# Causal masks of the last attention: from TensorE products to VectorE operations

## The edit

The masks on TensorE are gone. In the first round, VectorE's maximum of a tile with masked keys becomes one operation that adds a table (`hide`) to the scores, writes them back and takes the maximum. In the second round the scores stay unmasked; after the exponentials of a group one VectorE operation (`cover`) takes the minimum of the 128 diagonal queries of its four heads (128x512) and a table (`show`) that is 0 where the key is hidden and 3e38 elsewhere. `add_up` waits for it. `cover` of a group stands in VectorE's sequence at the second head of the next group. VectorE waits for the tables at the start, TensorE no longer does.

```diff
--- before.py
+++ after.py
@@ -2213,7 +2213,8 @@
         acc_out = [sem(f"acc_out{i}") for i in range(2)]
         identb = io["sb_identb"]
         if causal:
-            mask = sb("mask", [P, 2 * HALVES, P], BF16)
+            hide = sb("hide", [P, CH], BF16)
+            show, shown = sb("show", [P, HALVES, P], BF16), sem("shown")
         STORES = 2 * GH * 16
 
         def head_of(n):
@@ -2235,7 +2236,7 @@
                                          ).then_inc(acc_out[it % 2], 16)
 
                 if causal:
-                    load(sp, mask_in, [(mask[:, :, :], io["mask"])])
+                    load(sp, mask_in, [(hide[:, :], io["hide"]), (show[:, :, :], io["show"])])
                 stacks.load(sp, 1)
                 router.sync_store(sp)
                 for hg in range(2, NG):
@@ -2296,10 +2297,6 @@
                     q0 = qc * CH + qt * P
                     mm = pe.matmul(slot[:, 0:k1 - k0], qst[0:ROWS, h, q0:q0 + P], kst[0:ROWS, h, k0:k1],
                                    start=True, stop=True)
-                    edge = qt * STEP
-                    if causal and k0 <= edge < k1:
-                        mm = pe.matmul(slot[:, edge - k0:edge - k0 + STEP], identb[:, :], mask[:, 0:HALVES, :],
-                                       start=False, stop=True, skip_group_check=True)
                     mm.then_inc(ring.filled, 1)
 
                 def scores(it, g, hh):
@@ -2313,14 +2310,14 @@
                     slot = score[:, n % NSC, :]
                     mm = pe.matmul(slot[:, 0:CH - lo], kst[:, h, g * P:(g + 1) * P], qst[:, h, qc * CH + lo:(qc + 1) * CH],
                                    start=True, stop=True)
-                    if causal:
-                        mm = pe.matmul(slot[:, 0:P], identb[:, :], mask[:, HALVES + g % HALVES, :],
-                                       start=False, stop=True, skip_group_check=True)
                     mm.then_inc(score_mm, 1)
 
                 def add_up(it, g):
                     h0 = it % NG * GH
-                    pe.wait_ge(prob_ready, (it * KT + g + 1) * GH)
+                    if causal:
+                        pe.wait_ge(shown, it * KT + g + 1)
+                    else:
+                        pe.wait_ge(prob_ready, (it * KT + g + 1) * GH)
                     if g == 0 and it > 0:
                         pe.wait_ge(acc_read, it)
                     elif g == 0:
@@ -2332,8 +2329,6 @@
                                        start=(g == 0), stop=(g == KT - 1), skip_group_check=True)
                     mm.then_inc(av_mm, 1)
 
-                if causal:
-                    pe.wait_ge(mask_in, 16)
                 pe.wait_ge(stacks.ones_in, 16)
                 for e in order:
                     if e[0] == "find":
@@ -2388,13 +2383,26 @@
                     qt, half, k0, k1 = tile
                     if tile == tiles[0] and n >= GH:
                         dve.wait_ge(max_ready, n - GH + 1)
-                    dve.tensor_reduce(mx[:, hh, qt, half:half + 1], slot[:, 0:k1 - k0], AX.X,
-                                      ALU.max).then_inc(ring.emptied, 1)
+                    if causal and k0 <= qt * STEP < k1:
+                        dve.tensor_tensor_reduce(out=slot[:, 0:k1 - k0], in0=slot[:, 0:k1 - k0],
+                                                 in1=hide[:, CH - (k1 - k0):CH], scale=1.0, scalar=-3e38, op0=ALU.add,
+                                                 op1=ALU.max, accum_out=mx[:, hh, qt, half:half + 1]
+                                                 ).then_inc(ring.emptied, 1)
+                    else:
+                        dve.tensor_reduce(mx[:, hh, qt, half:half + 1], slot[:, 0:k1 - k0], AX.X,
+                                          ALU.max).then_inc(ring.emptied, 1)
                     if tile == tiles[-1]:
                         ring.wait_emptied(dve, entry)
                         if n >= GH:
                             dve.wait_ge(mparts_ready, n - GH + 1)
                         dve.tensor_reduce(mxf[:, hh, :], mx[:, hh, :, :], AX.X, ALU.max).then_inc(max_ready, 1)
+
+                def cover(it, g):
+
+                    dve.wait_ge(prob_ready, (it * KT + g + 1) * GH)
+                    own = prob[:, g % 2, :, lows[g]:lows[g] + P]
+                    dve.tensor_tensor(own, own, show[:, g % HALVES, :].unsqueeze(1).to_broadcast([P, GH, P]),
+                                      ALU.min).then_inc(shown, 1)
 
                 def divide(it, g):
 
@@ -2414,14 +2422,20 @@
 
                 dve.memset(mx[:, :, :, :], -3e38).then_inc(mx_set, 1)
                 dve.wait_ge(mx_set, 1)
+                if causal:
+                    dve.wait_ge(mask_in, 32)
                 for e in order:
                     if e[0] == "find":
                         take(e[1])
+                    elif e[0] == "score" and causal and e[3] == 1 and e[1:3] != (0, 0):
+                        cover(*divmod(e[1] * KT + e[2] - 1, KT))
                     elif e[0] == "gate":
                         side.vector(dve, ring, e[1])
                     elif e[0] == "weigh":
                         side.vector_sum(dve, e[1])
                     elif e[0] == "sum":
+                        if causal and e[1:] == (NPASS - 1, KT - 1):
+                            cover(*e[1:])
                         divide(*e[1:])
                 if chunks > 1:
 
@@ -2761,8 +2775,8 @@
     query = half * P + np.arange(P)
     key = np.arange(HALVES * P)
     late = np.where(key[:, None] > query[None, :], -BIG, 0.0)
-    o["mask"] = np.concatenate([late.T.reshape(P, HALVES, P), late.reshape(HALVES, P, P).transpose(1, 0, 2)],
-                               axis=1).astype(bf)
+    o["hide"] = np.concatenate([np.zeros((P, CH - HALVES * P)), late.T], axis=1).astype(bf)
+    o["show"] = np.where(late == 0, 3e38, 0.0).reshape(HALVES, P, P).transpose(1, 0, 2).astype(bf)
     o["trig_own"] = np.ascontiguousarray(trig.reshape(P, 2, QT, HALVES, P)[:, :, :, half, :].reshape(P, 2, TQ))
     return o
 
```

## The program it belongs to

```python
q = _gelu(jnp.concatenate([q_c, q_r], axis=-1)).reshape(b, s, H, HD).transpose(0, 2, 1, 3)
k = _gelu(jnp.concatenate([k_c, k_r], axis=-1)).reshape(b, s, H, HD).transpose(0, 2, 1, 3)
scores = jnp.einsum('bhqd,bhkd->bhqk', q, k) * scale
causal = jnp.triu(jnp.ones((s, s), dtype=bool), k=1)
scores = jnp.where(causal[None, None], -jnp.inf, scores)
attn = jax.nn.softmax(scores, axis=-1)
out = jnp.einsum('bhqk,bhkd->bhqd', attn, v)
...
return out @ wo + bo
```

## Where the time went without the edit

| what | value |
|---|---|
| median time of 3 runs | 1230.18 us (1229.06 to 1230.86) |
| span of the profiled execution, slowest core | 1242.4 us |
| TensorE, VectorE, ScalarE, GpSimd busy in it | 1057.0, 733.9, 494.3, 295.5 us |
| L2301, mask of the first round, 256 columns | x64, median 273 ns, first start 1036.6, last 1181.6 us |
| L2317, mask of the second round, 128 columns | x128, median 219 ns, first start 1089.0, last 1219.6 us |
| L2391 in 975 to 1190 us | 128x512: x64, 688 ns; 128x256: x32, 420 ns |
| L1728 (an expert's first VectorE product) in 1085 to 1185 us | x17, median 689 ns |
| granted TensorE clock 1085 to 1186 us | 1.00 of full |

### Profiler output for the unedited kernel

One profiled execution on the slowest core, in us unless ns is written; L12 is line 12 of the kernel. 1 busy time (PEld: TensorE's weight loads), 2 busy tenths in 40 slices (PEclk: granted clock), 3 DMA queues, 4 the chain that ended last, 5 costly groups with the idle time before them and its releaser, 6 DMA issues. The chain is left out here.

```text
span 1242.4 us, 12350 instructions; the slowest of 8 cores (1211.8 to 1242.4 us)
## 1 busy us (share of the span) xinstructions
PE 1057.0 (85%) x4002; PEld 430.0 (35%) x4002; DVE 733.9 (59%) x1122; ACT 494.3 (40%) x831; POOL 295.5 (24%) x409
## 2 busy tenths in 40 slices
PE   7685777689899999999998357999999676799995
PEld 4231222256334344434445112333332142344432
DVE  4688999957333333333333645888897174566633
ACT  5255343240322433343334014666666541144451
POOL 2246777550000000000000012233232010443421
PEclk9776777888888899999998556999999977899997
DMA  4301000030510000000002780000000056500000
GB/s 118 70 0 27 0 0 1 0 120 1 181 60 1 1 1 0 1 1 0 1 1 67 147 174 9 5 6 6 6 5 7 10 142 147 216 1 6 6 5 15
DMA packets 20840, 48.56 MB, mean 39 GB/s; under 512 B 8481, under 2 KB 11162, under 8 KB 18402
## 3 DMA queue, kind: packets, MB, share of 16 engines
q1 hardware_dynamic: 19240, 47.62, 14.6%
q0 software_dynamic: 1536, 0.16, 0.1%
HBM read 42.87 MB, written 3.16 MB: 37 GB/s over the span
## 5 line engine op out<-in xcount | busy, mean ns | idle before, releaser
L2391 DVE TENSOR_REDUCE a_mx<-a_ring 128x1 f32<-128x512 f32 x352 | 218.7, 660 | 73.7 <-PE a_ring L2297 58.0
L2357 ACT ACTIVATE a_prob<-a_score 128x512 f32<-128x512 f32 (+3 forms) x384 | 184.6, 546 | 121.4 <-PE a_score L2314 81.3
L1363 DVE TENSOR_TENSOR f_hid<-f_pw,f_sg 128x512 f32<-128x512 f32 x160 | 106.9, 689 | 208.6 <-PE f_pw L1211 106.4
L1304 ACT ACTIVATE f_sg<-f_pg 128x512 f32<-128x512 f32 x162 | 96.2, 597 | 200.8 <-PE f_pg L1251 200.7
L2297 PE MATMUL a_ring<-e_kst,e_qst 72*128 72x512 bf16 x352 | 139.1, 407 | 32.3 <-DMA e_qst<-scratch2q 18.7
L2314 PE MATMUL a_score<-e_qst,e_kst 75*128 75x512 bf16 (+3 forms) x384 | 133.2, 362 | 26.4 <-DMA e_qst<-a_mrow 21.0
L1220 PE MATMUL f_acc<-f_hid,f_late 128*128 128x512 f32 x216 | 115.2, 617 | 0.2 <-DVE f_hid L1363 0.2
L1251 PE MATMUL f_pg<-xn,f_late 128*128 128x512 f32 x216 | 113.1, 606 | 1.9 <-ACT f_sg L1304 1.9
L741 POOL TENSOR_TENSOR ms_hc<-ms_hs,ms_c_sb 128x1024 f32<-128x1024 f32 x30 | 98.4, 3299 | 33.4 <-DVE ms_hs L763 33.4
L763 DVE TENSOR_TENSOR_SCAN ms_hs<-ms_decay,ms_drive 128x1024 f32<-128x1024 f32 x32 | 104.2, 3294 | 0.0
L1853 POOL MEMSET vst<- 128x2048 f32 x2 | 3.6, 1804 | 418.0 <-POOLq L64 418.0
(11 more groups left out here) (355 smaller groups left out, 1345.0 us busy)
## 6 DMA issues: line engine op xcount, KB each, us to landing
e_w<-in_e_w SPq DMA_DIRECT2D x10, 768.0 KB, 10.4
f_late<-in_e_w SPq DMA_DIRECT2D x6, 1152.0 KB, 15.4
wide<-table SPq DMA_DIRECT2D x24, 256.0 KB, 14.4
e_early<-in_e_w SPq DMA_DIRECT2D x3, 1152.0 KB, 13.5
e_kst<-scratch2k SPq DMA_DIRECT2D x36, 64.0 KB
e_qst<-scratch2q SPq DMA_DIRECT2D x12, 192.0 KB
e_kst<-scratch3k SPq DMA_DIRECT2D x36, 64.0 KB
wide<-table SPq DMA_DIRECT2D x16, 128.0 KB, 3.6
```

Of the source, the lines that this page charges most:

```text
L1304: act.activation(sg[:, k % BUF, :], pg[:, k % 2, :], ACT.Silu).then_inc(sg_ready, 1)
L1363: dve.tensor_tensor(hid[:, k % BUF, :], pw[:, r % QUAD, :], sg[:, k % BUF, :], ALU.mult).then_inc(hid_ready, 1)
L2357: act.activation(prob[:, g % 2, hh, lows[g]:CH], score[:, n % NSC, 0:CH - lows[g]], ACT.Exp, scale=scale).then_inc(prob_ready, 1)
L2391: dve.tensor_reduce(mx[:, hh, qt, half:half + 1], slot[:, 0:k1 - k0], AX.X, ALU.max).then_inc(ring.emptied, 1)
```

## On the chip

The kernel now needs 0.93% more time.

The changed kernel takes 1241.72 us (median of 4 runs) where the kernel before takes 1229.62 us: a ratio of 1.0093, with a 95% interval of 1.0075 to 1.0112. It is slower by about 0.9%, or 11.5 us. One of the four executions of the changed kernel took 1309.55 us, with a lower granted clock on four cores, and is left out of the ratio; the other three took 1239.23 to 1243.41 us.

A forecast was written before the change was run, and what follows sets the result against it. TensorE was taken to set the pace in the last attention. Waits of 8.5 and 3 us against 4 us gained gave net about 7 us slower: 1237 us, range 1223 to 1251, chance of slower 0.68.

The forecast's parts named there:

- 17 groups with an expert step: Last attention, 1085 to 1186 us: products with the values wait for the late minimum, 17 x 0.5 = 8.5 us slower.
- 7 groups without one: Last attention, about 7 groups without an expert: each gains some 0.5 us of mask time, 4 us in all.
- the last pass: Last 8 groups: the minimum would end at about 1216.0, L2331 had started at 1215.60; 8 x 0.4 = 3 us slower.
- The time won on TensorE: Last attention: removed mask products save 7.0 + 7.0 = 14 us, of which some 12 us could be won.
- The first round's part: 64 mask products of 256 columns at 0.11 us, 7.0 us; about a quarter run before 1085 us, where TensorE waits anyway.
- The 128 mask products of the second round: Last attention: 128 removed mask products of 128 columns, put at 0.055 us each, 7.0 us saved on TensorE.
- The wait of a group: Products with the values wait for a minimum behind both expert products and maxima; an expert group ends 0.3 to 0.8 us later.
- The mask inside the maximum costing nothing beyond the maximum: First round on VectorE: adding the mask inside the maxima costs nothing beyond the maximum's 0.69 us.
- VectorE's load as the rival: Experiments' rival: VectorE has too much work wherever it stands, 1236 to 1243 us with the minimum earlier; no chance given.

## Afterwards

### Why the prediction was right, and where it was off

The prediction said slower by 7 us, 1237 us in the range 1223 to 1251, because the products with the values would wait for a minimum that stands late in VectorE's sequence. Measured were 1241.7 us, 0.9% or 11.5 us slower, and this wait is the reason. But one of the three terms of the sum had the wrong sign, and a lower clock of TensorE, which costs several us, was no term at all.

**The main cause.** TensorE waits for the minimum that VectorE takes of the probabilities. In core 0 the products with the values stood 14.7 us for it, in 18 waits of up to 1.6 us, where no such wait had been. With the minimum moved ahead of the expert step in VectorE's sequence, and the same operations otherwise, the stretch of the masked attention (from the first to the last score product of its second round, 130.5 us in the kernel before) shrank from a median of 144.8 us to 126.0 to 127.6 us, and the kernel's ratio to the kernel before was 0.9965 (0.9926 to 1.0004), so at least no longer slower. With the minimum left late but taken of a tile that nobody reads, the ratio was 1.0005. With the second round's masks alone on VectorE it was 1.0090; with the first round's alone it was 0.9963.

**The sum, as measured in core 0 in that stretch.** It went from 130.5 to 143.2 us, 12.7 us more. TensorE's idle time rose from 2.3 to 19.2 us, which is +16.9 us, and its busy time fell from 128.2 to 124.0 us, which is -4.2 us. These 4.2 us are what is left of the products taken away after a lower clock has lengthened the others. At full clock the remaining 580 products took 117.7 us with the minimum moved and 120.4 us with the minimum on a tile that nobody reads; why the two differ is open. By these prices 7.8 to 10.5 us of work were saved, and the clock of 0.96 took 3.6 to 6.3 us of it back.

**The three terms of the forecast.** It counted 17 groups with an expert step before the last pass, 7 groups without one, and the last pass. The same can be read from start to start of the groups' products with the values: from the 1st to the 25th group 100.8 us pass in core 0 of the kernel before and 109.9 us in core 7 of the changed kernel, and from the 25th to the 32nd 25.7 and 27.2 us.

| term | forecast | measured |
|---|---|---|
| 17 groups with an expert step, at 0.5 us | +8.5 us | +6.8 us |
| 7 groups without one, at some -0.5 us | -4 us | +2.3 us |
| the last pass | +3 us | +1.5 us |
| sum | +7.5 us, taken as 7 | +10.6 us |

The last pass is measured over seven of its eight groups, and the 6.8 us hold one short dip of the clock (see below).

So the groups without an expert step gained nothing: each took 0.1 to 0.8 us longer than before, and six of the seven waited 0.40 to 0.94 us for the minimum. In two such groups of core 0 the products start 3.05 us apart and had started 2.26 us apart. The other two terms were put too high, and that the forecast of 7 us came near the measured time is in part luck: these errors work against each other.

**The time won on TensorE** was put at 12 us and was 7.8 to 10.5 us. The first round's part, 45 mask products in the stretch at 0.11 us each, was sized well: moved alone it saved 4.5 us of TensorE, of which 4.2 us reached the end of the stretch. The 128 mask products of the second round, put at 7 us, saved 3.3 to 6.0 us.

**The wait of a group** is where the size varied most. In core 0 fifteen of the sixteen groups of the first two passes waited, for 0.36 to 1.65 us and 13.2 us in all; in the third pass, where every minimum took 0.67 to 0.69 us, two groups waited, 1.2 us in all. Part of the reason is the minimum itself. It was put at 0.69 us. Of 32 in core 0, 23 took 0.67 to 0.69 us. The other nine took 0.83 to 1.64 us, 1.32 us on average, and these are the nine that began while GpSimd's multiplication for an expert was running; every one of them ended 0.54 to 0.56 us after GpSimd's operation. Where it was the minimum that began first, 12 times, it took its 0.68 us and GpSimd's operation took 1.45 to 1.67 us in place of 1.25 to 1.29. With that GpSimd operation cut to 64 columns of 512 the mean minimum was 0.68 us, the waits for it came to 9.4 to 9.9 us and the stretch to 135.2 to 136.7 us, against 13.6 to 15.4 and 140.5 to 146.9 us with the full operation. The Trainium skill (SBUF — State Buffer, "SBUF: two separate sides") says why the two would meet: VectorE operations with two SBUF inputs and GpSimd operations that read SBUF share a pair of ports under an exclusive lock, and whichever starts first has it for its whole instruction. The trace agrees in who is delayed: always the one that begins second. It is not delayed by all of the overlap, as 0.54 to 0.56 us after GpSimd's end is less than the 0.67 us of a minimum alone.

**The mask inside the maximum costing nothing beyond the maximum** was nearly so: 701 ns instead of 689, but with a second VectorE instruction of 140 ns behind each, 6.3 us in the stretch. It did no harm when the minimum was absent: with the first round's masks alone on VectorE the stretch took 126.3 us.

**The clock was no term of the sum.** On core 0, after two stretches of 4 us in which TensorE was busy for 3.09 and 2.35 us, it was granted 0.50 of full speed for the next 4 us and 0.68 for the 4 after. Such a dip, over after 4 to 12 us, is found on no core of the kernel before in its 130.5 us. The changed kernel has one on the core with the shortest stretch, 140.5 us, where the 580 products took 120.65 us at a mean clock of 0.99, and four on a core that needs 146.9 us, where they took 128.61 us at 0.93. So the clock makes the difference between a loss of 10 us and one of 16 us in the stretch, from core to core. With the minimum moved, four cores had one dip and needed 1.5 us more than the four without. If the one dip of the shortest stretch cost the same, 8.5 us of loss would be left without any clock loss; that is an estimate from these two numbers. That the waits cause the dips is inferred, from the order in time and from their number: none in the kernel before, none or one per core with the minimum moved, one to four in the changed kernel. Why cores with nearly the same waits have different numbers of dips stays open. A steady 0.81, as two cores had for the last fifth of the stretch with the first round's masks alone on VectorE, is another thing: no wait for a minimum exists there and TensorE was busy for 9.4 to 9.6 of every 10 us.

**VectorE's load as the rival.** VectorE is busy for 98 of 143 us in the stretch, so it is not full. Its load matters only through its place: with the minimum left late but with no reader waiting, the ratio was 1.0005, not the gain, since TensorE waited 4.3 us for ring banks that the delayed maxima held, against 0.6 us with the minimum placed earlier.

**What the second round's move is worth at best.** With the minimum well placed the stretch took 126.0 us on the cores at full clock, and with the first round's masks alone moved 126.3 us. Another 6.0 us of TensorE work (123.7 to 117.7) thus bought 0.3 us: 4.0 us went into the remaining waits for the minimum, 3.2 us instead of 2.3 us into those for ScalarE, and the rest into short gaps.

### What to carry to other kernels

Before work is moved from a busy engine to a half idle one, find who waits for its result and what stands before it in the receiving engine's sequence: here 7.8 to 10.5 us of TensorE work were saved and 16.9 us of idle time came in, though VectorE had room. Place such an operation where the engine idles anyway, here ahead of the wait for the tanh; the same operations then cost 4.0 us of waiting instead of 14.7. Count a VectorE operation with two SBUF inputs as longer where a GpSimd operation on SBUF will already be running, here up to 1.64 us for 0.68. And do not take short waits of TensorE at their length alone: here several of them close together were followed by a lower clock.

### What the runs showed of the hardware

- A minimum of 128x512 on VectorE, both inputs in SBUF, and a multiplication of 128x512 on GpSimd delay each other, and it is the one that begins second that pays. The minimum took 0.67 to 0.69 us when it met none or began first, and 0.83 to 1.64 us when it began second, ending 0.54 to 0.56 us after GpSimd's operation. GpSimd's operation took 1.25 to 1.29 us, and 1.45 to 1.67 us when the minimum had begun first.
- Waits of TensorE of 0.82 to 1.65 us, four within 15 us, were followed by a fall of the granted clock from 1.00 to 0.50; the kernel before, with 2.3 us of idle time in 130.5 us, never left 1.00 there. The Trainium skill (TensorE: Matmul & The Clock Gate, "Part 1: The HAM clock gate") describes two levels, 1.2 and 2.4 GHz, and a gate that goes by how busy the engine has been; the 0.50 agrees with the lower one.
- Besides these dips two traces show a clock that stays at 0.81: two cores with the first round's masks alone on VectorE, and two with the second round's alone. In the second case the stretch took 154.2 us, against 141.0 to 142.4 us on the other six.
- A combined add and maximum is two instructions on VectorE: 701 ns for 128x512 and then 140 ns to read the result out.
